# ScalarE's Silu for tanh and a VectorE multiply-add in an expert gate, and the place of a scan's decay exponentials

### What is the reference?

```python
deltaA = jnp.exp(jnp.einsum('bld,dn->lbdn', delta, A))          # 4 x 1024 tokens, 512 channels, 16 states
def step(h, inp):
    dA, dBu, c = inp
    h = dA * h + dBu
    return (h, jnp.einsum('bdn,bn->bd', h, c))
...
h = jax.lax.ragged_dot(x_rep_sort, w1, group_sizes)             # tokens sorted by expert, 512 -> 1792
h = jax.nn.silu(h) * jax.lax.ragged_dot(x_rep_sort, w3, group_sizes)
out_sort = jax.lax.ragged_dot(h, w2, group_sizes)               # 1792 -> 512
```

### What does the change do?

ScalarE writes silu of the gate's half of PSUM to `hidden` in place of tanh of its half. The VectorE operation that made `(tanh + 1) * x` is gone with its semaphore, and the value step is a plain product. The exponentials `(1, 0)` and `(1, 1)`, which stood behind the chunks 2 and 3, stand with the other two at the head of the block. The tables of ScalarE's functions are loaded by instructions that the compiler places; the program has none of them by hand.

```diff
             def tanh(k, f):
                 eng.wait_ge(up_done, k * NF + f + 1 + 1)
                 eng.wait_ge(hid_done, k * NF + before(f, RING3) + 1)
-                eng.activation(hid[RING3[f]][:, :], ph[RING4[f]][:, 0:SLOTS], ACT.Tanh, scale=0.5).then_inc(tanh_done, 1)
+                eng.activation(hid[RING3[f]][:, :], ph[RING4[f]][:, 0:SLOTS], ACT.Silu).then_inc(tanh_done, 1)
...
-            WHEN = {2: (1, 0), 3: (1, 1)}
...
-                        if scan is not None and f in WHEN:
-                            decay(scan, *WHEN[f])
...
                 if scan is not None:
-                    decay(scan, 0, 0)
-                    decay(scan, 0, 1)
+                    for i in range(2):
+                        for c in range(2):
+                            decay(scan, i, c)
...
-            def gate(k, f):
+            def value(k, f):
                 eng.wait_ge(tanh_done, k * NF + f + 1)
-                eng.scalar_tensor_tensor(out=hid[RING3[f]][:, :], in0=hid[RING3[f]][:, :], scalar=1.0,
-                                         in1=ph[RING4[f]][:, 0:SLOTS], op0=ALU.add, op1=ALU.mult).then_inc(gate_step, 1)
-
-            def value(k, f):
-                eng.wait_ge(gate_step, k * NF + f + 1)
-                eng.scalar_tensor_tensor(out=hid[RING3[f]][:, :], in0=hid[RING3[f]][:, :], scalar=0.5,
-                                         in1=ph[RING4[f]][:, SLOTS:2 * SLOTS], op0=ALU.mult, op1=ALU.mult).then_inc(val_done, 1)
+                eng.tensor_tensor(hid[RING3[f]][:, :], hid[RING3[f]][:, :], ph[RING4[f]][:, SLOTS:2 * SLOTS],
+                                  ALU.mult).then_inc(val_done, 1)
...
-                        gate(k, f)
                         if 0 < f < NF - 1:
                             hidden_lo(k, f - 1)
                         value(k, f)
```

More of the change, by code:

```diff
@@ L757, in experts_and_scan @@
         tanh_done = sem("tanh_done")
-        gate_step = sem("gate_step")
         val_done = sem("val_done")
@@ L1111, in no_rows @@
                     kept(k + 1, 0, AHEAD + 1)
-                    if scan is not None:
-                        for f in WHEN:
-                            decay(scan, *WHEN[f])
                 kind = meta(eng, 5, k, 2)
                 if scan is not None:
-                    decay(scan, 0, 0)
-                    decay(scan, 0, 1)
+                    for i in range(2):
+                        for c in range(2):
+                            decay(scan, i, c)
                 with eng.If(kind > 0):
@@ L1259, in no_rows @@
                     eng.wait_ge(xT_ready, k * 2 + 2)
-                    eng.sem_inc(gate_step, NF)
                     eng.sem_inc(val_done, NF)
```

### What did one profiled run look like?

How to read it: one execution, slowest core, us unless ns; L and a number is a source line. 1 busy time by engine, 2 the same in 40 slices (tenths; PEclk the granted TensorE clock), 3 DMA queues, 4 the chain that set the end, 5 groups by cost and what they waited for, 6 DMA issues and landing times. The chain is left out here.

```text
span 3515.2 us, 62002 instructions
## 1 busy us (share of the span) xinstructions
PE 3110.4 (88%) x18320; PEld 2593.3 (74%) x18321; DVE 2595.4 (74%) x3145; ACT 1114.6 (32%) x1933; POOL 593.9 (17%) x550
## 2 busy tenths in 40 slices
PE   5698989896598989989999999899989899999569
PEld 2274746464598978888888888898889788888535
DVE  4514141413699799979979997997999899799724
ACT  2203030302334344333343343434343343433200
POOL 0240000000111211111121111121112112111234
PEclk8799999998799999999999999999999999999889
DMA  9212121211534444354364353436243543543389
GB/s 342 99 51 94 51 95 48 94 49 66 183 109 144 140 139 149 106 182 151 102 189 136 112 153 127 161 95 190 104 140 119 171 149 104 183 153 100 126 268 323
DMA packets 280418, 483.12 MB, mean 137 GB/s; under 512 B 22996, under 2 KB 170964, under 8 KB 258040
## 3 DMA queue, kind: packets, MB, share of 16 engines
q1 hardware_dynamic: 226424, 317.39, 26.6%
q0 software_dynamic: 40832, 139.60, 13.5%
q10 hardware_dynamic: 13056, 25.17, 1.9%
HBM read 363.49 MB, written 118.58 MB: 137 GB/s over the span
## 5 line engine op out<-in xcount | busy, mean ns | idle before, releaser
L956 PE MATMUL ph<-x_hi,w_hi 128*128 128x256 f32 x3944 | 1144.4, 290 | 106.6 <-DVE x_lo L1167 89.0
L956 PE MATMUL ph<-x_hi,w_lo 128*128 128x256 f32 x3944 | 1131.1, 287 | 0.0
L956 PE MATMUL ph<-x_lo,w_hi 128*128 128x256 f32 x3944 | 1130.9, 287 | 0.0
L956 PEld LDWEIGHTS ph<-x_hi,w_hi 128*128 128x128 f32 x3944 | 770.1, 195 | 152.2 <-issue 127.1
L956 PEld LDWEIGHTS ph<-x_lo,w_hi 128*128 128x128 f32 x3944 | 771.1, 196 | 10.7
L956 PEld LDWEIGHTS ph<-x_hi,w_lo 128*128 128x128 f32 x3944 | 771.0, 195 | 0.0
L1201 DVE TENSOR_TENSOR_SCAN h_states<-dA,h_states 128x1024 f32<-128x1024 f32 x256 | 585.1, 2286 | 8.3
L1042 ACT ACTIVATE h_hi<-hidden 128x256 fp32r<-128x256 f32 x490 | 203.7, 416 | 1005.2 <-DVE hidden L1178 1005.1
L970 PE MATMUL po<-w_hi,h_hi 128*128 128x512 f32 x980 | 395.1, 403 | 64.2 <-DVE h_lo L1183 64.1
L970 PE MATMUL po<-w_lo,h_hi 128*128 128x512 f32 x980 | 387.4, 395 | 0.0
L970 PE MATMUL po<-w_hi,h_lo 128*128 128x512 f32 x980 | 383.2, 391 | 0.0
(11 more groups left out here) (182 smaller groups left out, 3782.7 us busy)
## 6 DMA issues: line engine op xcount, KB each, us to landing
bc<-bc_d SPq DMA_DIRECT2D x130, 1024.0 KB, 4.7
w_raw<-in_w SPq DMA_DIRECT2D x336, 256.0 KB, 3.7
ys_d<-og POOLq DMA_DIRECT2D x72, 512.0 KB, 5.5
xin<-in_x SPq DMA_DIRECT2D x8, 1024.0 KB, 9.0
xn_d<-xno ACTq DMA_DIRECT2D x8, 1024.0 KB, 9.6
xnT_d<-xnT ACTq DMA_DIRECT2D x8, 1024.0 KB, 8.1
xn_b<-xnT_d SPq DMA_DIRECT2D x4, 2048.0 KB, 8.9
sr_d<-sr_piece SPq DMA_DIRECT2D x32, 256.0 KB, 2.4
```

What stands on the lines that cost most here:

```text
L956: last = eng.matmul(ph[RING4[f]][:, n * SLOTS:(n + 1) * SLOTS], w[f][:, at:at + P], x[:, c, :], start=(n == 0 and c == 0 and p == 0), stop ...
```

### How long did it take before?

| what | value |
|---|---|
| time, median of 3 runs | 3512.54 us (3512.5, 3512.54, 3522.6) |
| span of the profiled execution | 3515.2 us |
| its mean granted TensorE clock | 0.958 |
| PE busy | 3110.4 us, 88% |
| DVE busy | 2595.4 us, 74% |
| ACT busy | 1114.6 us, 32% |
| stretch 1800 to 2400 us of the long stage, 600 us | PE 563.51, DVE 547.19, ACT 230.20 us busy |
| ACT hidden<-ph (tanh), L1037 | x491, mean 378 ns |
| DVE hidden<-hidden,ph (gate), L1173 | x490, mean 405 ns |
| ACT h_hi<-hidden, L1042 | x490, mean 416 ns |
| ACT dA<-delta_b,A (exponential), L1055 | x256, mean 1143 ns |
| DVE w_lo<-w_raw,w_hi (split), L1157 | x112, median 1752 ns |

### What did the forecast say?

VectorE, nearly without a gap, and TensorE, almost as full, were taken as near the limit. Heads 0.9 us later times 64 gave 58 us, taken as 55 in all: 3567 us, range 3480 to 3625.

### Faster or slower?

Change in run time: +2.4%.

The changed kernel takes 3602.38 us (median of 4 runs, 3595.26 to 3603.52) against 3517.51 us for the kernel before in the same comparison: a ratio of 1.0242, 95% interval 1.0225 to 1.026. It is slower by 85 us.

A forecast was written before the change was run, and what follows sets the result against it.

The forecast's parts named there:

- two loads of 1.283 us a scan block: On ScalarE at the block's head: Silu and Exp need two table loads a scan block, 1.283 us each.
- VectorE's second scan 2.7 us later: At the block's head: VectorE's second scan waits for loads, four exponentials, h_hi, Silu and value, starting 2.7 us later.
- four gate operations fall away ahead of `x_lo`: On VectorE, later in the block: four gates fewer save 1.3 us, so x_lo starts at 37.2, not 35.78.
- All seven gate operations of a block: On VectorE: seven gate operations removed at an estimated 0.33 us each, a relief of 2.3 us a block.
- what follows `x_lo`: To the next head: half of x_lo 0.65, 24 matmuls 2.9, Silu 0.4, gap 1.49; head 0.9 us later.
- the 58 it had: Over the long stage: each next head 0.9 us later, times 64, gives 58 us.
- blocks with new weights would hide part of the wait: Blocks with new weights hide part of the head wait, but ScalarE splits their first weight later; no separate size.
- The strongest way to the other side: Loads fall into ScalarE's waiting, VectorE keeps 2.3 us a block, TensorE's idle is mostly recovered: about 3440 us; faster 0.22.

The follow-up runs named there:

- the move alone: The kernel before with all four exponentials at the head of the block, tanh and the gate operation kept: 3547.31 us, ratio 1.0099.

### Why was the prediction right on the direction and short on the size?

The forecast was 3567 us, 55 us more than before; measured were 3602 us, 85 us more. The main cause of the 85 us is the two table loads that Silu and Exp need in each of the 64 blocks with a scan step, since they stand in ScalarE's chain at the block's head, which VectorE waits for. With tanh in Silu's place and nothing else altered, so without those loads, the kernel took 3451.7 us against 3602.4: 151 us for the loads. Up to 36 of the 151 us can be matmuls at TensorE's lower clock, as its busy time fell from 3133.4 to 3097.1 us with the loads gone. The measured sum, each step against the one before it:

| step | time us | difference |
|---|---|---|
| kernel before | 3515.2 | |
| gate operation of VectorE taken away | 3413.5 | -102 |
| exponentials moved to the head as well | 3451.7 | +38 |
| Silu for tanh as well, with its loads (the changed kernel) | 3602.4 | +151 |

The first three times were taken beside each other, the last beside other runs of the kernel before (3517.5 us), hence 87 us in this table and 85 in the direct comparison.

Point by point:

- **The prediction expected two loads of 1.283 us a scan block, ahead of the first exponential and ahead of the next Silu.** That is what the trace shows: 64 loads before Exp and 71 before Silu, 63 of these behind the exponentials of a block, all of 1283 ns. The kernel before ran exponentials and tanh through the whole stage with one load, at its start. The Trainium skill, page "ScalarE: Activation LUTs", section "Table sets: the hidden batching unit", says that tables are loaded as named sets and that exp and tanh share one; the trace of the kernel before agrees, with that one load ahead of 256 exponentials and 491 tanh.
- **It put VectorE's second scan 2.7 us later.** It came 2.49 us later: 9.40 us behind ScalarE's function of chunk 0, where it had been 6.91. The trace shows the chain link by link as it was forecast: load, four exponentials, ScalarE's copy `h_hi`, load, Silu and VectorE's value step.
- **It let four gate operations fall away ahead of `x_lo`, 1.3 us.** `x_lo` is VectorE's operation that the next block's first matmuls wait for. From the second scan to the next `x_lo` the block before took 2035.78 - 2016.08 = 19.70 us. After, with 32.29 us from one `x_lo` to the next, it took 2050.99 + 32.29 - 2064.93 = 18.35 us, 1.35 less. All seven gate operations of a block were priced at 0.33 us each, and the 490 of the stage took 160 us of VectorE, 0.33 each.
- **It was short in what follows `x_lo`.** It counted 0.65 us for half of `x_lo` and 2.9 for the matmuls, 3.55 us to ScalarE's next function. The trace after has 2055.15 - 2050.99 = 4.16 us there, as the block before had (41.80 - 1.49 - 0.39 - 35.78 = 4.14, with 0.39 for tanh): 0.92 us from `x_lo` to the first matmul and not 0.65, and 0.35 us from the end of the matmuls to the function, for which it had no term. So the whole of 2.49 - 1.35 = 1.14 us went on into the block. The forecast's terms put the next block's head 0.84 us later than before, and it took 0.9. It came that near by luck in part: its `x_lo` stood 1.42 us later and not 1.14, and the 0.6 us missing behind it made up for that. From `x_lo` to `x_lo`, blocks at the full clock grew by 1.05 us, from 31.25 to 32.3; times 64 that is 67 us, against the 58 it had.
- **It said that blocks with new weights would hide part of the wait.** They did not. The thirteen blocks with two splits of new weights on VectorE lost 1.0 us each, like those with none at the full clock, and the twelve with five splits lost 27.7 / 12 = 2.3 us each. Part of the 2.3 goes with the clock: four of the twelve, with about as long at half the clock as most had before, went from 39.5 to some 41.0 us, and most of the others, with about twice as long at it, to 42.0.
- **It had no term for TensorE's clock.** In the changed kernel TensorE waits longer for `x_lo`, 127.0 us in all where it was 89.0, and in 11 of the 37 blocks without splits the block is 33.7 to 34.2 us long and not 32.3; each of them holds a stretch at half the clock, and the shorter ones hold none. In one of them TensorE was without work for 1.99 us, ran nine matmuls at a granted clock of 1.00 and the next fifteen at 0.50. The kernel before had such blocks too, 7 of the 37, of 31.9 to 32.3 us and not 31.25. The excess of these blocks over the shorter ones is 6.2 us before and 17.6 after, so the clock goes with 11 of the 46 us that the blocks without splits lost. TensorE's busy time over the span is 23 us longer for the same 18320 matmuls. So up to 23 us of the 85 is work slowed in this way; no run changed the clock alone, so how much of it lay on the critical path stays open.

The strongest way to the other side that the forecast named was that the loads would fall into time in which ScalarE waits anyway. That mechanism is real, but not at the head. With Silu kept and the exponentials (1, 0) and (1, 1) back behind chunks 2 and 3, the kernel has 396 loads in the stage and takes 3500.1 us, 15 us less than the kernel before, while the changed one has 144 loads and takes 3602.4. Measured against the kernels with tanh, 396 loads apart cost 3500.1 - 3413.5 = 87 us, 0.22 us each on average, and 144 mostly at the head cost 151 us, 1.05 us each. Even those 87 us go with the two loads at the head: they put VectorE's second scan 7.30 us behind ScalarE's function of chunk 0, where it stood 5.72 with tanh in the same order, and 64 x 1.58 is 101 us. Nothing is left for the four loads behind the chunks 2 and 3, and ScalarE still waits 1.52 us for VectorE behind the first pair's load and exponential.

The Trainium skill, page "ScalarE: Activation LUTs", section "Table sets: the hidden batching unit", has the rule to batch activation calls by set, not by function. Here the measurement goes the other way: the kernel that batches its four exponentials has fewer loads and is 102 us slower.

### What carries over to other kernels?

A table load costs by where it stands: in a gap in which ScalarE waits for another engine it is nearly free, and in a chain that an engine near its limit waits for it costs nearly in full (here 2.4 us a block of the 2.57 that two loads take). So do not group calls of a function for the number of loads alone; first look in the timeline for who waits behind the group. When an engine near its limit gives up work, check that the operation that replaces it does not stretch a chain which that engine then waits for: here VectorE lost 160 us of work and gained 247 us of waiting.

### What did the runs show of the hardware that was not expected?

- A switch of tables cost little more than its load. In the changed kernel ScalarE's copy `h_hi` starts at 2062.47 and Silu at 2064.18, 1.71 us apart with a load of 1.28 between them; in the kernel with the move alone the same pair stands 2041.68 to 2041.99, 0.31 us apart. The load adds 1.40 us. The Trainium skill, page "ScalarE: Activation LUTs", section "What ACT_TABLE_LOAD costs", states about 1283 ns for the load, and the trace agrees (1283). The Trainium skill adds there about 1380 ns of drain for every switch. The trace shows none: there are 0.02 us between the end of `h_hi` and the load, and 0.01 us between the load and Silu, and the wait ahead of a block's first exponential was 1.49 us without a load and is 1.46 us ahead of the load.
- In one block TensorE's granted clock went to 0.50 for fifteen of the matmuls behind a wait of 1.99 us, only after nine at the full clock; in the next it stayed at 1.00 behind a wait of 1.45 us. The same 24 matmuls took about 1.4 us longer.
- Silu takes as long as tanh on 128x256 from PSUM: a mean of 381 ns against 378.
